# A four-layer graph kernel: the order of work in its opening is changed

### What does this kernel compute?

```python
def _L0_gnn_ref(h, W, a, adj):
    Wh = jnp.einsum('bni,io->bno', h, W)
    a1 = a[:Fout, 0]
    a2 = a[Fout:, 0]
    s1 = Wh @ a1
    s2 = Wh @ a2
    e = jax.nn.leaky_relu(s1[:, :, None] + s2[:, None, :], negative_slope=ALPHA)
    mask = jnp.where(adj == 0, jnp.float32(-1000000000.0), jnp.float32(0.0))
    e = e + mask[None, :, :]
    attention = jax.nn.softmax(e, axis=2)
    h_prime = jnp.einsum('bnm,bmo->bno', attention, Wh)
    return jax.nn.elu(h_prime)

# --- layer 0 (adj_resnorm) ---
x = _layernorm(x + _L0_gnn_ref(x, L0_gnn_W, L0_gnn_a, adj), axis=-1)
# layers 1 to 3: other attention formulas over the same adj, each with residual and layer norm
```

### Which lines change?

The x of the first batch is turned behind the second adjacency tile and projected after the fourth; its top is found, turned and spread between tiles 5 to 7. The x of the second batch is turned behind tile 7 and projected at the end of the opening, behind the flags, where the first step of the layer did it before. The two bank pairs swap names, so that the flags go through the banks of `ps_out` and the last tile through those of `ps_row[1]`; the second batch's row scores wait for the copy of the last tile instead of that of the flags. The weights' first product moves to the second half of `ps_x`, and VectorE's copies for it stand one tile later. No arithmetic is added or taken away.

```diff
--- before.py
+++ after.py
@@ -337,7 +337,7 @@
     row_used = mem.sbuf("row_used", [P, 1])
     mem.psum("beside0")
     mem.psum("beside1")
-    turned = [mem.psum(f"turned{k}") for k in range(2)]
+    turned = [mem.psum(f"turned{k}") for k in range(2)][::-1]
     degree = mem.sbuf("degree", [P, TILES])
     empty_wide = mem.sbuf("empty_wide", [P, TILES, P])
     loaded = [mem.semaphore(f"loaded{t}") for t in range(TILES)]
@@ -345,7 +345,7 @@
         mem.semaphore(n) for n in ("consts", "masked", "turned_full", "copied", "last_copied", "empty_full",
                                    "empty_ready"))
     adj_v = ins["adj"].rearrange("(t p) j -> p t j", p=P)
-    first_w, first_products = additive.ps_x[0:DIM, 0:DIM], additive.ps_row[0][:, 0:P + 1]
+    first_w, first_products = additive.ps_x[0:DIM, HALF:HALF + DIM], additive.ps_row[0][:, 0:P + 1]
 
     def load_additive(engine, layer, w_name, a_name):
         for half in range(2):
@@ -406,20 +406,21 @@
             dve.wait_ge(loaded[t], 16)
             dve.tensor_scalar(rows[:, t, :], adj[:, t, :], 0.0, 0.0, ALU.is_gt, ALU.add,
                               accum_out=degree[:, t:t + 1]).then_inc(masked, 1)
-            if t == 1:
+            if t == 2:
                 weights.copy_w(0, first_w)
-            if t == 3:
+            if t == 4:
                 weights.copy_products(0, first_products)
+            if t == 6:
+                additive.find_tile_top(0)
+        additive.find_minus_top(0)
+        additive.find_top(0)
         dve.wait_ge(masked, TILES)
         dve.tensor_scalar(empty_wide[:, :, :], degree[:, :].unsqueeze(2).to_broadcast([P, TILES, P]), 0.0, None,
                           ALU.is_equal).then_inc(empty_ready, 1)
-        additive.find_tile_top(0)
-        additive.find_minus_top(0)
-        additive.find_top(0)
+        additive.copy_tops(0)
         dve.wait_ge(turned_full, TILES)
         dve.tensor_copy(keep.mask[:, :, (TILES - 1) * P:],
                         turned[1][:, :].rearrange("j (t i) -> j t i", i=P)).then_inc(last_copied, 1)
-        additive.copy_tops(0)
         dve.wait_ge(consts, 13)
         dve.wait_ge(empty_full, 1)
         dve.tensor_scalar(keep.empty[:, :], turned[0][:, :], row_used[:, 0:1], None, ALU.mult).then_inc(empty_ready, 1)
@@ -434,12 +435,14 @@
             act.activation(keep.mask[:, :, i * P:(i + 1) * P],
                            turned[i % 2][:, :].rearrange("j (t i) -> j t i", i=P), ACT.Copy)\
                .then_inc(copied, 1)
-            if i == 4:
+            if i == 1:
                 additive.copy_x(0)
-        additive.copy_hidden(0)
-        additive.copy_mean(0)
+            if i == 3:
+                additive.copy_hidden(0)
+                additive.copy_mean(0)
+            if i == 5:
+                additive.copy_x(1)
         additive.factors(0, 0)
-        additive.copy_x(1)
 
     def tensor():
         pe.wait_ge(consts, 13)
@@ -453,27 +456,30 @@
             last.then_inc(turned_full, 1)
             if i == 1:
                 weights.turn_w(0, first_w)
+                pe.wait_ge(keep.first_x_loaded, 16)
+                additive.turn_x(0)
             if i == 2:
                 weights.multiply_w(0, first_products)
+            if i == 3:
+                pe.wait_ge(weights.prod_ready, 2)
+                additive.project(0)
             if i == 4:
-                pe.wait_ge(keep.first_x_loaded, 16)
-                pe.wait_ge(weights.prod_ready, 2)
-                additive.turn_x(0)
+                additive.turn_top(0)
             if i == 5:
-                additive.project(0)
-        additive.turn_top(0)
-        additive.spread_tops(0)
-        additive.turn_x(1)
+                additive.spread_tops(0)
+            if i == 6:
+                additive.turn_x(1)
         pe.wait_ge(copied, TILES - 1)
         pe.wait_ge(empty_ready, 1)
         for t in range(TILES):
             last = pe.matmul(turned[0][:, t * P:(t + 1) * P], empty_wide[:, t, :], keep.ident[:, :],
                              start=True, stop=True)
         last.then_inc(empty_full, 1)
+        additive.project(1)
 
     stage = Stage()
     stage.sync, stage.gpsimd, stage.vector, stage.scalar, stage.tensor = sync, gpsimd, vector, scalar, tensor
-    stage.empty_ready = empty_ready
+    stage.empty_ready, stage.last_copied = empty_ready, last_copied
     return stage
 
 
@@ -855,7 +861,8 @@
         def step(b):
             n, s = first + b, b % 2
             ahead = b + 1 < BATCH
-            if ahead:
+            if ahead and n:
+
                 project(n + 1)
             multiply_empty(n)
             for t in range(TILES):
@@ -2366,7 +2373,7 @@
         def wait_row(n):
 
             if n == 1:
-                nc.tensor.wait_ge(start.empty_ready, 2)
+                nc.tensor.wait_ge(start.last_copied, 1)
             if n == BATCH:
                 nc.tensor.wait_ge(feature.total_ready, BATCH)
                 nc.tensor.wait_ge(weights.built, 16)
```

### Where does the old version spend its time?

One profiled execution on the slowest core, in us unless ns is written; L12 is line 12 of the kernel. 1 busy time (PEld: TensorE's weight loads), 2 busy tenths in 40 slices (PEclk: granted clock), 3 DMA queues, 4 the chain that ended last, 5 costly groups with the idle time before them and its releaser, 6 DMA issues.

```text
span 2000.9 us, 51840 instructions
## 1 busy us (share of the span) xinstructions
PE 1896.6 (95%) x22356; PEld 1177.6 (59%) x22356; DVE 1629.2 (81%) x1923; ACT 1246.1 (62%) x2296; POOL 587.4 (29%) x443
## 2 busy tenths in 40 slices
PE   7999889999999899999999999999999999999983
PEld 5888767778888544554554545545455455454542
DVE  5999868868999777878888888788887887888863
ACT  3777776655787566556566565665655656656642
POOL 0333377853323200212123122131221211312215
PEclk8999999999999999999999999999999999999996
DMA  6000000000000000010010110100101101011010
GB/s 176 3 4 3 3 1 1 1 1 3 3 4 3 1 23 22 13 39 22 18 29 12 39 28 13 39 17 23 28 12 39 28 13 38 8 34 28 12 46 14
DMA packets 51899, 42.19 MB, mean 21 GB/s; under 512 B 35160, under 2 KB 38296, under 8 KB 51672
## 3 DMA queue, kind: packets, MB, share of 16 engines
q1 hardware_dynamic: 50312, 38.59, 7.1%
q10 hardware_dynamic: 1360, 0.30, 0.1%
HBM read 25.76 MB, written 4.72 MB: 15 GB/s over the span
## 4 chain that ended last, share of the span: by engine, by line
PE 59%; DVE 4%; POOL 1%; issue 1%; ACT 0%; DMA 0%; SPq 0%; ACTq 0%
PE fourth_ps_out L1518 22%; PE fourth_ps_scores L1468 8%; PE fourth_ps_out L1533 6%; PE fourth_ps_scores L1471 5%; PE fourth_ps_scores L1474 5%; DVE fourth_weights L1179 3%; PE fourth_ps_scores L1492 2%; PE fourth_ps_prep L1433 2%; PE fourth_ps_prep L1443 2%; PE fourth_ps_scores L1495 1%; PE fourth_ps_scores L1501 1%; PE fourth_ps_scores L1498 1%; PE fourth_ps_prep L1425 1%; DVE fourth_cat L1158 1%; PE fourth_ps_prep L1402 1%
## 5 line engine op out<-in xcount | busy, mean ns | idle before, releaser
L1179 DVE TENSOR_TENSOR fourth_weights<-fourth_weights,keep_mask 128x1024 f32<-128x1024 f32 x512 | 666.1, 1342 | 108.8 <-ACT fourth_weights L1337 106.8
L1337 ACT ACTIVATE fourth_weights<-fourth_ps_scores 128x1024 f32<-128x1024 f32 x512 | 497.1, 1024 | 347.0 <-PE fourth_ps_scores L1474 325.8
L1518 PE MATMUL fourth_ps_out<-fourth_weights,fourth_x_stage 128*64 128x512 f32 x2048 | 498.2, 605 | 4.9 <-DVE fourth_weights L1179 4.9
L609 DVE SCALAR_TENSOR_TENSOR additive_weights<-additive_ps_row,additive_gain,keep_mask 128x1024 f32<-128x1024 f32 x256 | 319.4, 1267 | 2.7 <-ACT additive_ps_row L724 2.7
L846 PE MATMUL additive_ps_out<-additive_values,additive_weights 128*64 128x65 f32 x8192 | 287.4, 227 | 28.8 <-DVE additive_weights L609 23.2
L846 PEld LDWEIGHTS additive_ps_out<-additive_values,additive_weights 128*64 128x64 f32 x8192 | 260.5, 140 | 54.2 <-DVE additive_weights L609 36.2
L1518 PEld LDWEIGHTS fourth_ps_out<-fourth_weights,fourth_x_stage 128*64 128x64 f32 x2048 | 124.2, 136 | 251.6 <-issue 216.1
L1468 PE MATMUL fourth_ps_scores<-fourth_g_high,fourth_x_high 64*128 64x512 f32 x1024 | 229.3, 444 | 2.1 <-ACT fourth_weights L1337 2.1
L1468 PEld LDWEIGHTS fourth_ps_scores<-fourth_g_high,fourth_x_high 64*128 64x128 f32 x1024 | 95.9, 183 | 200.4 <-issue 102.2
L1471 PE MATMUL fourth_ps_scores<-fourth_g_high,fourth_x_low 64*128 64x512 f32 x1024 | 201.8, 390 | 0.0
L1474 PE MATMUL fourth_ps_scores<-fourth_g_low,fourth_x_high 64*128 64x512 f32 x1024 | 201.5, 390 | 0.0
(11 more groups left out here) (211 smaller groups left out, 2753.4 us busy)
## 6 DMA issues: line engine op xcount, KB each, us to landing
fourth_recip_wide<-recip_out SPq DMA_DIRECT2D x128, 128.0 KB, 2.9
opening_adj<-in_adj SPq DMA_DIRECT2D x8, 512.0 KB, 7.8
fourth_h_high<-fourth_h_high SPq DMA_DIRECT2D x32, 128.0 KB, 2.8
fourth_h_low<-fourth_h_low SPq DMA_DIRECT2D x32, 128.0 KB, 2.4
out<-keep_x SPq DMA_DIRECT2D x16, 256.0 KB, 2.6
dens_out<-fourth_mixture SPq DMA_DIRECT2D x64, 4.0 KB
keep_x<-in_x SPq DMA_DIRECT2D x1, 768.0 KB, 12.8
fourth_dens<-dens_out SPq DMA_DIRECT2D x32, 8.0 KB, 1.6
```

Source lines behind the costliest of these rows:

```text
L609: dve.scalar_tensor_tensor(out=weights[t % RING][:, :], in0=ps_row[s][:, :], scalar=gain[s][:, t:t + 1], in1=keep.mask[:, t, :].bitcast(F3 ...
L1179: dve.tensor_tensor(buf, buf, keep.mask[:, st.t, cols(half)].bitcast(F32).unsqueeze(1) .to_broadcast([P, 2, HALF]), ALU.mult).then_inc(wei ...
L1337: act.activation(weights[st.slot + half][:, :], ps_scores[half][:, :], ACT.Exp)\
L1518: last = pe.matmul(ps_out[rows(g), cols(half)], x_stage[st.s][:, st.t, g, :], weights[st.slot + half][:, cols(g)], start=(st.t == 0), stop ...
```

### How long did it take before?

| what | value |
|---|---|
| time, median of 3 | 2003.58 us (2003.11 to 2005.33) |
| profiled execution | 2003.08 us, span 2000.9 us |
| mean granted clock of TensorE | 0.982 |
| busy PE / DVE / ACT / POOL | 95% / 81% / 62% / 29% |
| chain that ended last | PE 59%, DVE 4%, POOL 1% |
| granted clock in 40 equal slices | 8999999999999999999999999999999999999996 |
| PE in 40 equal slices | 7999889999999899999999999999999999999983 |

### Faster or slower?

About level: a run takes 0.26% less time than it did.

The changed kernel takes 1999.05 us (median of 11, 1995.55 to 2001.52). The kernel before, timed beside it, takes 2004.4 us (median of 11, 2001.23 to 2006.79). The ratio is 0.9974 with a 95% interval of 0.9965 to 0.9983: faster by 0.26%, about 5.2 us. The profiled execution took 1999.37 us, with a span of 1997.1 us.

A forecast was written before the change was run, and what follows sets the result against it. Behind the first 50 us TensorE is nearly always busy, so its lead there lasts. Estimated lead 5.5 us at the first multiply block, about 5 kept if the stall moves along: 2003.6 - 5.1 = 1998.5 us, range 1994.5 to 2003.8.

The forecast's parts named there:

- the lead at the first multiply block: TensorE's second batch in the opening: first multiply block starts near 27.8 instead of 33.38, an estimated lead of 5.5 us.
- the stall inside the first batch: TensorE's 2.40 us wait on issue, resuming at 42.49, then 4.40 us for 91 matmuls; expected to move forward with TensorE.
- The early order of the first batch: Opening: first batch's tops moved between tiles; flags start about 22.3 instead of 25.39, first weigh 3 us earlier.
- the sum: Forecast lead of 5.5 us: first weigh 3 us earlier, the rest from the projection's overlap and shorter idle time ahead.
- The second projection: Second batch's projection on TensorE: runs beside the flags' copy, about 24.3 to 26.8, with shorter idle time ahead of it.
- the open question: Whether the stall inside the first batch moves with TensorE: about 1998.5 us, about 2003 or about 1995.
- it moves with TensorE: Stall in first batch: packet's delay counts from when TensorE asks for it; about 5 us kept, 1998.5 us.
- it stays until the large load of x is through: Stall in first batch: packet held to the same time as before; lead eaten whole, time about 2003 us.
- the fetch escapes the load: Stall in first batch: the earlier instruction fetch avoids the large x load; up to 9 us gained, about 1995 us.

### Why was the prediction right?

The prediction was 1998.5 us, faster by about 5.1 us, and the time came out at 1999.05 against 2004.4 us, faster by 0.26%. The direction, the size and the main mechanism were right. Two of its terms were mis-sized, the lead at the first multiply block and the stall inside the first batch, and that they cancelled is partly luck. The main cause of the gain is that the first batch is prepared between the adjacency tiles: from the start of the last tile's mask to the first multiply block the kernel before needs 16.12 us and the changed one 10.76.

- **The early order of the first batch is the main cause.** It was forecast to bring the flags' start from 25.39 to 22.3 and the first weigh 3 us forward; measured were 21.80 and 3.49 us. Counted from one, the first batch's x is now turned after the second tile (before, after the fifth) and projected after the fourth (before, after the sixth), and its tops are found between tiles. Behind the last tile's transposes TensorE turns nothing but the flags (after a wait of 0.82 us for ScalarE's copy of the seventh tile), and their copy is what the first weigh waits for. From the start of the last tile's mask to the first weigh it is 11.40 us in the kernel before and 9.34 in the changed one. A run that kept only this and put the second batch and the banks back started the first multiply block at 26.49 us, where the changed kernel had 26.59 and the kernel before 33.38, and took 1998.63 us (0.2% under before, interval 0.11 to 0.29%).

- **A part of the lead came from VectorE, which the sum did not name.** Before, VectorE stood idle for 1.56 us after the second tile, until the attention vector arrived, and for 0.76 us until the weights' product was there:

```profile
9.76 0.15 DVE L215 COPY weights_a_wide<-keep_a_cols 64x1 f32<-64x1 f32 x1 [1.56 <-DMA keep_a_cols<-in_L_gnn_a]
...
13.57 0.16 DVE L229 COPY keep_w_aug<-additive_ps_row 128x1 f32<-128x1 f32 x1 [0.76 <-PE additive_ps_row L224]
...
17.26 1.21 DVE L407 TENSOR_SCALAR_CACHE_REDUCE opening_rows<-opening_adj 128x1024 f32<-128x1024 int32 x1
```

  With the weights' copies one tile later it fits the third tile's mask into the first wait, and finds the product ready, as the changed kernel's timeline shows:

```profile
8.27 1.22 DVE L407 TENSOR_SCALAR_CACHE_REDUCE opening_rows<-opening_adj 128x1024 f32<-128x1024 int32 x1
...
10.24 0.15 DVE L215 COPY weights_a_wide<-keep_a_cols 64x1 f32<-64x1 f32 x1 [0.74 <-DMA keep_a_cols<-in_L_gnn_a]
...
13.20 0.14 DVE L229 COPY keep_w_aug<-additive_ps_row 128x1 f32<-128x1 f32 x1
...
15.83 1.21 DVE L407 TENSOR_SCALAR_CACHE_REDUCE opening_rows<-opening_adj 128x1024 f32<-128x1024 int32 x1
```

  The last tile's mask (the last row of each) starts at 15.83 us instead of 17.26, so 1.43 of the 3.59 us at the flags are this; the other 2.16 us are the shorter way from the last mask to the flags (6.92 us before, 4.76 after, each from the end of the mask to the flags' start). Not every execution has these 1.43 us. Of the four traces with the new order, the changed kernel's and that of the first batch's early order alone have the last mask at 15.83 and 15.68; the one with only the banks put back and the one of the changed kernel with its large load of x split have it at 17.35 and 17.07, for in them the third tile's transposes took 1.91 and 1.92 us and VectorE waited 0.76 and 0.72 us for the product again. The way from the last mask's start to the first multiply block is short in all four, 10.76 to 11.16 us against 16.12 and 16.20 in the two traces with the old order.

- **The second projection overlapped as forecast, but not because of the moves made for the second batch.** The forecast counted on it beginning beside the flags' copy and on shorter idle time ahead of it. Both came: it starts at 23.69 us, ahead of the copy at 23.97, and the 1.50 us that TensorE waited for the copied x before are gone. But with the second batch's moves and the bank swap put back, the first multiply block still started at 26.49 us. In TensorE's own order the projection stands right behind the flags in either kernel; what held it was ScalarE's copy of x, and the early order of the first batch lets that finish sooner by itself. The early copy of the second x even delays the first weigh, by 1.0 us (from the last mask's start 8.32 us without it, 9.34 with it). The bank swap, put back alone, let the row scores wait 0.25 us and left the ratio at 0.9973.

- **The lead at the first multiply block was mis-sized**: forecast 5.5 us, measured 6.79. Of the 6.79 us, 1.43 are the earlier start of the last mask, for which the sum had no term, and 5.36 the shorter way from there. From the first weigh to the block the kernel before needs 4.72 us and the changed one 1.42. 1.66 of these 3.30 us are the projection's earlier start relative to the first weigh: before, it started 0.18 us behind it, after the wait that this row of the kernel before shows, and now 1.48 us ahead of it.

```profile
28.84 0.43 PE L791 MATMUL additive_ps_x<-keep_w_aug,additive_x_sum 128*128 128x64 f32 x2 [1.50 <-ACT additive_x_turned L688]
```

  The other 1.64 us lie between the projection's start and the block (4.54 us before, 2.90 after). The same matmuls run there, and the difference is TensorE's clock: before, they ran in a stretch in which the granted clock was at half (1.2 GHz) for a part of the time (0.62 over the 4.54 us, 2.03 us for the row scores), after at the full 2.4 GHz (1.00 over the 2.90 us, 1.08 us for the row scores). The windows from 30 to 35 us of the kernel before and from 25 to 30 us of the changed one end in granted clock, DMA share and GB/s:

```profile
30.00:35.00 5.00, 5.00 (x82) 3.13 (x83) 2.60 (x4) 0.72 (x2) 0.00 (x0) 0.67 1.11 218
```

```profile
25.00:30.00 5.00, 4.98 (x116) 3.52 (x116) 4.97 (x8) 0.87 (x3) 0.00 (x0) 1.00 0.59 142
```

  Before, TensorE had waited 1.50 us for the copied x just ahead of that half-clock stretch; in the changed kernel it goes from the flags into the projection without a gap. The Trainium skill (TensorE: Matmul & The Clock Gate, The HAM clock gate) states that the clock follows how busy the engine has recently been and is throttled when it idles; these two stretches agree.

- **The stall moved with TensorE, which was the open question.** Three cases were forecast: it moves with TensorE and about 5 us are kept; it stays until the large load of x is through and nothing is kept; the fetch escapes the load and up to 9 us are gained. The first happened. (What the third is worth was seen with the load itself moved away: 1994.18 us.) The wait ended at 36.82 us instead of 42.49, well before the load was through (the DMA engines are filled until about 41 us in the changed kernel). It grew by 1.04 us, though, from 2.40 to 3.44, and the matmuls after it again took 4.38 us for 91, at a granted clock of 0.62. The fetch itself was delayed by the same 4.7 to 5.0 us in both kernels; but without the load the packet comes 2.8 us ahead of the matmul group in the old order and only 1.8 us ahead in the new one, so by these figures the same delay leaves TensorE about 1 us longer without instructions. So the surplus of the lead was eaten there, and 5.68 us were left at the first divide: the two mis-sized terms cancelled.

- **The stall is a late instruction fetch behind the large load.** With that load split and moved out of the first batch the wait on issue was gone in both kernels: before, 2000.55 us instead of 2003.36, changed, 1994.18 us. The queue that the profile of the kernel before names instruction moves 176 packets of 0.02 MB, one for every 254 of TensorE's 22356 matmuls and as many weight loads, so they are read here as TensorE's:

```profile
q8 instruction: 176, 2.88, 0.6%
```

  The Trainium skill (Runtime: NRT & Kernel Launch, Instruction fetch mechanics) states that an engine's instructions stream in 16 KiB blocks fetched while it works, mostly hidden. The packets agree, and here one of them was not hidden: it came 2.1 and 3.0 us behind the start of a matmul group that it leads by 2.8 and 1.8 us without the load, and in each of five such waits, in four kernels, TensorE resumed 2.5 to 2.9 us after the packet. The Trainium skill (DMA: Bandwidth & Descriptors, Queues, rings and completion order) states that a DMA engine serves its queues in turn, packet by packet; that agrees with a fetch that is delayed but not held until the load's end (34.1 us against about 41). Why the delay is near 5 us and not less was not measured.

The rest of the kernel hands the lead on. It is 5.42 us from the second batch to the end of the first layer, and at the borders between layers it varies, with the time that TensorE's clock spends at half there. That this variation is not the change's doing is argued from its going both ways (5.42 us down to 3.4 behind the first layer, 3.3 up to 4.8 behind the third) and from the spread of single executions, not shown by a run.

### What carries over to other kernels?

Look at each engine's waits in an opening and put work that does not need the late data into them: here the first batch's preparation between the tiles, and one tile's mask in a wait for a small load. Before crediting a moved piece with a gain, check where it stood in the order of its own engine; the second projection was already next in line. And put back the parts of a change one by one: here the first batch's early order alone brought the first multiply block as far forward as the whole change. Last, look for large loads under an engine with many small instructions: splitting one and issuing its parts as they were needed gained 3.0 us in the old order (interval 1.2 to 4.8) and about 4.4 us in the new one (9.6 us under the kernel before with it, 5.2 us without).

### What did the runs show of the hardware?

A large load on one queue (218 GB/s) delayed an instruction fetch on another by 4.7 to 5.0 us, enough to stop TensorE for 2.40 to 3.44 us although all its data were ready. After the stall the granted clock over the next 91 matmuls was 0.62 in the kernel before (4.40 us), in the changed one (4.38 us) and in the one with the banks put back (4.47 us, after a wait of 2.96). It did not fall after each such stall: in the run with only the first batch's early order a wait of 2.47 us on issue was followed by 91 matmuls in 2.90 us, at a granted clock of 1.00:

```profile
35.66 2.90 PE L850 MATMUL additive_ps_out<-additive_values,additive_weights 128*64 128x65 f32 x91 [2.47 <-issue]
...
42.74 0.56 PE L836 MATMUL additive_ps_out<-additive_mean_row,keep_empty 32*64 32x65 f32 x18 [1.48 <-issue]
```

That same run met a second wait on issue, of 1.48 us, in the next batch: TensorE came to its next packet while the load was still running (the packet moved at 40.1 us), and gave back part of what the full clock had saved (its lead over the kernel before fell from 46.92 - 38.60 = 8.32 us at the first divide to 6.58 at the second).
